# Last W1 products with the rounded half first, and batch norm statistics read from the PSUM banks

### Which function is being tuned?

```python
def _L1_gnn_ref(features, A, W1, b1, g1, be1, W2, b2, g2, be2):
    def _batchnorm(x, gamma, beta):
        mu = jnp.mean(x, axis=0)
        var = jnp.var(x, axis=0)
        return (x - mu) * jax.lax.rsqrt(var + EPS) * gamma + beta
    ...
    agg = jnp.einsum('nm,bmd->bnd', A_hat, features)
    x = agg.reshape(-1, d)                                  # 8192 rows, d = 128
    h = jax.nn.relu(_batchnorm(x @ W1.T + b1, g1, be1))     # 256 columns
    out = h @ W2.T + b2                                     # 128 columns
    out = _batchnorm(out, g2, be2)
    return out.reshape(b, n, -1)
...
x = x + _L0_gnn_ref(h, adj, ...)      # two graph convolutions and four LSTMs
h = jnp.maximum(_layernorm(x, axis=-1), 0.0)
x = x + _L1_gnn_ref(h, adj, ...)
```

### Which lines change?

The last graph's W1 products are ordered by chunk: for both halves of the columns first the two matmuls that need only the rounded aggregate (`agg_hi`), then the one with `agg_lo`. They go to four banks. VectorE takes `bn_stats` from the banks, without the bias, and adds the bias to the means of those four entries; ScalarE's copies to SBUF follow behind. While the last aggregate is under way, 14 of the 16 entries of each half are combined into one 3-number entry, so that the final `bn_aggr` reads 15 numbers in place of 96. The second batch norm gets its statistics from the banks as well, ahead of the bias addition, with the first 14 entries combined after the 14th product. In the factors, -gamma times the mean is computed while GpSimd takes the power; two dependent steps remain in place of three, and none of them waits on a semaphore between them.

```diff
@@ -61,6 +61,19 @@
 
 FIRST_CONSTS, CONSTS, CONSTS_SET = 3, 15, 5
 EARLY_TILES = 4
+
+
+
+
+EACH_STATS, PART_STATS = 6, 3
+COMBINED = B * NC - NC
+FIRST_STATS = COMBINED * EACH_STATS
+ALL_STATS = FIRST_STATS + PART_STATS + NC * EACH_STATS
+
+
+def stats_entry(n):
+    at = n * EACH_STATS + (PART_STATS if n >= COMBINED else 0)
+    return slice(at, at + EACH_STATS)
 
 
 SPILLED = B // 2
@@ -225,14 +238,15 @@
         diag = place("diag", [P, NT])
         deg = place("deg", [P, 3, NT])
         dinv = place("dinv", [P, NT])
-        hstats = place("hstats", [P, 2, B * NC, 6])
-        zstats = place("zstats", [P, B * NC, 6])
+        hstats = place("hstats", [P, 2, ALL_STATS])
+        zstats = place("zstats", [P, 1, ALL_STATS])
         bnm = place("bnm", [P, 2, 2])
         bnv = place("bnv", [P, 2])
         bnr = place("bnr", [P, 2])
         bns = place("bns", [P, 2])
         bnt = place("bnt", [P, 2])
         bnu = place("bnu", [P, 2])
+        bnn = place("bnn", [P, 2])
         assert at[0] <= nc.sbuf_usable_end, (at[0], nc.sbuf_usable_end)
         kept_hidden = {B - 4: hb, B - 3: hid_over_h2, B - 2: hid_over_y, B - 1: last_hid}
 
@@ -253,6 +267,7 @@
 
             return (small + small if front is None else acc + [gate_ps[FORGET], small[0]])[n]
 
+        last_hid_bank = acc + small
 
         def is_last(g):
             return g.loop is None and g.base == B - 1
@@ -479,6 +494,13 @@
                                          ACT.Relu)
                     t += rows * n
                 ins.then_inc(h2_ready, 1)
+
+            def last_hidden_set(g):
+
+                for n in range(4):
+                    act.wait_ge(hid_stats, g.count(4, n + 1))
+                    act.activation(hidden_piece(g, n), last_hid_bank[n][:, :], ACT.Identity,
+                                   bias=bn1[:, 0, n % 2:n % 2 + 1]).then_inc(hid_set, 1)
 
             def hidden(g, n, front):
                 m = n % 2
@@ -528,8 +550,7 @@
                     hidden(late, 1, front)
                     hidden(late, 2, front)
                     hidden(late, 3, front)
-                    for n in range(4):
-                        hidden(ended, n, front)
+                    last_hidden_set(ended)
             periods(act, stage)
 
             act.wait_ge(bn1_ready, 1)
@@ -764,7 +785,20 @@
                     dve.wait_ge(hid_set, g.count(4, n + 1))
                     fence(n)
                     at = g.base * NC + c if g.loop is None else g.loop * NC + (g.base * NC + c)
-                    dve.bn_stats(hstats[:, m, at, :], hidden_piece(g, n)).then_inc(hid_stats, 1)
+                    entries = hstats[:, m, 0:FIRST_STATS].rearrange("p (n s) -> p n s", s=EACH_STATS)
+                    dve.bn_stats(entries[:, at, :], hidden_piece(g, n)).then_inc(hid_stats, 1)
+
+            def last_hidden_stats(g):
+
+                for n in range(4):
+                    c, m = n // 2, n % 2
+                    dve.wait_ge(hid_ps, g.count(4, n + 1))
+                    fence(n)
+                    dve.bn_stats(hstats[:, m, stats_entry(COMBINED + c)], last_hid_bank[n][:, :]).then_inc(hid_stats, 1)
+                dve.wait_ge(hid_stats, 4 * B)
+                means = hstats[:, :, FIRST_STATS + PART_STATS:].rearrange("p m (n s) -> p m n s", s=PART_STATS)[:, :, :, 1]
+                dve.tensor_tensor(means, means, bn1[:, 0, :].unsqueeze(2).broadcast_to([P, 2, 2 * NC]),
+                                  ALU.add).then_inc(bn_own, 1)
 
             def split_weights():
                 split(w1_stage, w1_hi[:, :], w1_lo[:, :], w1_hi_set, 1, w1_split)
@@ -775,6 +809,18 @@
                     dve.wait_ge(w_hi_ready, n + 1)
                     dve.tensor_tensor(lo, stage_, hi.bitcast(F32), ALU.subtract).then_inc(w_lo_ready, 1)
                 dve.wait_ge(w_lo_ready, 2 * MAX_SKIP - 1)
+
+            def first_combined(all_stats, weights, own):
+
+                w = all_stats.shape[1]
+                for m in range(w):
+                    ins = dve.bn_aggr(all_stats[:, m, FIRST_STATS + 1:FIRST_STATS + PART_STATS], all_stats[:, m, 0:FIRST_STATS])
+                ins.then_inc(bn_own, 1)
+                dve.memset(all_stats[:, :, FIRST_STATS:FIRST_STATS + 1], float(COMBINED * CH))
+                dve.tensor_scalar(bnn[:, 0:w], weights[:, 1, :], -1.0, None, ALU.mult)
+                dve.wait_ge(bn_own, own + 1)
+                squares = all_stats[:, :, FIRST_STATS + 2]
+                dve.tensor_scalar(squares, squares, float(COMBINED * CH), None, ALU.mult).then_inc(bn_own, 1)
 
             def stage(coming, front, lstm, ended, back, late):
                 start = front is not None and front.loop is None and front.base == 0
@@ -837,35 +883,45 @@
                     last_features(ended, late)
                     hidden_stats(late)
                     scaled_aggregate(ended, 0)
+                    dve.wait_ge(hid_stats, 4 * (B - 1))
+                    first_combined(hstats, bn1, 0)
                     scaled_aggregate(ended, 1)
-                    hidden_stats(ended)
+                    last_hidden_stats(ended)
             periods(dve, stage)
 
-            def batchnorm(which, all_stats, weights, ready):
-
-                w = len(all_stats)
+            def batchnorm(which, all_stats, weights, own, ready):
+                w = all_stats.shape[1]
+                dve.wait_ge(bn_own, own)
                 for m in range(w):
-                    ins = dve.bn_aggr(bnm[:, m, :], all_stats[m])
+                    ins = dve.bn_aggr(bnm[:, m, :], all_stats[:, m, FIRST_STATS:])
                 ins.then_inc(bn_own, 1)
-                dve.wait_ge(bn_own, 3 * which + 1)
+                dve.wait_ge(bn_own, own + 1)
                 dve.tensor_scalar(bnv[:, :], bnm[:, :, 1], EPS, None, ALU.add).then_inc(bn_step, 1)
+                if which == 0:
+                    dve.tensor_tensor(bnu[:, :], bnm[:, :, 0], bnn[:, :], ALU.mult).then_inc(bn_own, 1)
+                else:
+
+                    dve.scalar_tensor_tensor(out=bnu[:, 0:1], in0=bnm[:, 0:1, 0], scalar=weights[:, 0, 0:1], in1=bnn[:, 0:1],
+                                             op0=ALU.add, op1=ALU.mult).then_inc(bn_own, 1)
+                dve.wait_ge(bn_own, own + 2)
                 dve.wait_ge(bn_rstd, which + 1)
-                dve.tensor_tensor(bns[:, 0:w], bnr[:, 0:w], weights[:, 1, :], ALU.mult).then_inc(bn_own, 1)
-                dve.wait_ge(bn_own, 3 * which + 2)
-                dve.tensor_tensor(bnu[:, 0:w], bnm[:, 0:w, 0], bns[:, 0:w], ALU.mult).then_inc(bn_own, 1)
-                dve.wait_ge(bn_own, 3 * which + 3)
-                dve.tensor_tensor(bnt[:, 0:w], weights[:, 2, :], bnu[:, 0:w], ALU.subtract).then_inc(ready, 1)
-
-            dve.wait_ge(hid_stats, 4 * B)
-            batchnorm(0, [hstats[:, m, :, :].rearrange("p n s -> p (n s)") for m in range(2)], bn1, bn1_ready)
+                dve.tensor_tensor(bns[:, 0:w], bnr[:, 0:w], weights[:, 1, :], ALU.mult)
+                for m in range(w):
+                    ins = dve.scalar_tensor_tensor(out=bnt[:, m:m + 1], in0=bnr[:, m:m + 1], scalar=bnu[:, m:m + 1],
+                                                   in1=weights[:, 2, m:m + 1], op0=ALU.mult, op1=ALU.add)
+                ins.then_inc(ready, 1)
+
+            batchnorm(0, hstats[:, :, :], bn1, 3, bn1_ready)
             for n in range(B * NC):
                 dve.wait_ge(z_ps, n + 1)
+                dve.bn_stats(zstats[:, 0, stats_entry(n)], gate_ps[n % 4][:, :]).then_inc(z_stats, 1)
                 piece = z[:, W2_ORDER[n // NC], (n % NC) * CH:(n % NC + 1) * CH]
                 dve.tensor_scalar(piece, gate_ps[n % 4][:, :], bn2[:, 0, 0:1], None, ALU.add).then_inc(z_set, 1)
-                dve.wait_ge(z_set, n + 1)
-                dve.bn_stats(zstats[:, n, :], piece).then_inc(z_stats, 1)
+                if n == COMBINED - 1:
+                    dve.wait_ge(z_stats, COMBINED)
+                    first_combined(zstats, bn2, 5)
             dve.wait_ge(z_stats, B * NC)
-            batchnorm(1, [zstats[:, :, :].rearrange("p n s -> p (n s)")], bn2, bn2_ready)
+            batchnorm(1, zstats[:, :, :], bn2, 7, bn2_ready)
 
             with dve.Fori(0, B // 2) as i:
                 pair = Graph(0, i)
@@ -1049,6 +1105,21 @@
                                      stop=n == NT - 1)
                 if NT - 1 in tiles:
                     last.then_inc(rowsum_ps, 1)
+
+            def last_hidden(g, c):
+
+                of_chunk = slice(c * CH, (c + 1) * CH)
+                pe.wait_ge(agg_hi_set, g.count(NC, c + 1))
+                pe.wait_ge(agg_scaled, g.count(NC, 0))
+                pe.wait_ge(hid_set, g.count(4, 0))
+                for m in range(2):
+                    for n, part in enumerate((w1_hi, w1_lo)):
+                        pe.matmul(last_hid_bank[2 * c + m][:, :], part[:, m * P:(m + 1) * P], agg_hi[:, of_chunk],
+                                  start=n == 0, stop=False)
```

(9 more changed lines are left out.)

### What did one profiled run look like?

How to read it: one execution, slowest core, us unless ns; L and a number is a source line. 1 busy time by engine, 2 the same in 40 slices (tenths; PEclk the granted TensorE clock), 3 DMA queues, 4 the chain that set the end, 5 groups by cost and what they waited for, 6 DMA issues and landing times.

```text
span 709.4 us, 11779 instructions
## 1 busy us (share of the span) xinstructions
PE 671.4 (95%) x3860; PEld 587.2 (83%) x3860; DVE 507.9 (72%) x1353; ACT 327.2 (46%) x715; POOL 36.3 (5%) x46
## 2 busy tenths in 40 slices
PE   7988999799999999999999999999999999999975
PEld 7767888688898899988999899888988988878434
DVE  5866676777668776877687767876787477777675
ACT  5406445534354544454454554453545455432925
POOL 1010001010101010011001100110010001010000
PEclk9999999899999999999999999999999999999997
DMA  8740000000000000001000100010000000003308
GB/s 310 201 101 1 1 1 0 1 1 1 1 0 1 30 31 1 1 14 48 0 0 0 59 0 0 0 59 0 1 1 1 1 0 1 1 1 94 144 0 237
DMA packets 25561, 23.95 MB, mean 34 GB/s; under 512 B 2224, under 2 KB 19504, under 8 KB 25520
## 3 DMA queue, kind: packets, MB, share of 16 engines
q1 hardware_dynamic: 23360, 22.81, 9.9%
q10 hardware_dynamic: 2160, 0.61, 0.4%
HBM read 15.03 MB, written 8.39 MB: 33 GB/s over the span
## 4 chain that ended last, share of the span: by engine, by line
PE 75%; DVE 12%; issue 7%; ACT 3%; DMA 1%; POOL 1%; DVEq 0%; POOLq 0%; SPq 0%; ACTq 0%
PE bank L960 12%; PE bank L945 12%; PE bank L883 11%; PE bank L946 11%; PE bank L885 11%; PE bank L884 11%; PE bank L911 3%; PE bank L938 2%; DVE rec L675 1%; ACT cell_tanh L454 1%; DVE unsplit L698 1%; ACT gate L449 1%; DVE norm L587 1%; PE bank L954 1%; DVE cell L664 1%
## 5 line engine op out<-in xcount | busy, mean ns | idle before, releaser
L449 ACT ACTIVATE gate<-bank,bias 128x258 f32<-128x258 f32 (+1 forms) x392 | 171.5, 504 | 203.1 <-PE bank L885 202.3
L883 PE MATMUL bank<-state_hi,wih_hi 128*128 128x258 f32 (+1 forms) x392 | 122.3, 312 | 9.4 <-DVE state_lo L562 5.8
L884 PE MATMUL bank<-state_lo,wih_hi 128*128 128x258 f32 (+1 forms) x392 | 118.2, 302 | 0.0
L885 PE MATMUL bank<-state_hi,wih_lo 128*128 128x258 f32 (+1 forms) x392 | 118.2, 302 | 0.0
L945 PE MATMUL bank<-adj_hi,y_hi 128*128 128x512 f32 x256 | 101.6, 397 | 1.4 <-DVE y_hi L560 1.4
L946 PE MATMUL bank<-adj_lo,y_hi 128*128 128x512 f32 x256 | 100.9, 394 | 0.0
L675 DVE TENSOR_TENSOR rec<-gate,cell_tanh 128x258 f32<-128x258 f32 (+1 forms) x104 | 48.8, 470 | 54.5 <-ACT cell_tanh L454 54.5
L883 PEld LDWEIGHTS bank<-state_hi,wih_hi 128*128 128x128 f32 x392 | 74.5, 190 | 14.8 <-DVE state_lo L562 7.0
L454 ACT ACTIVATE cell_tanh<-cell 128x258 f32<-128x258 f32 (+1 forms) x112 | 50.5, 451 | 68.9 <-DVE cell L664 48.2
L884 PEld LDWEIGHTS bank<-state_lo,wih_hi 128*128 128x128 f32 x392 | 74.8, 191 | 2.9 <-issue 0.2
L885 PEld LDWEIGHTS bank<-state_hi,wih_lo 128*128 128x128 f32 x392 | 74.5, 190 | 0.0
(11 more groups left out here) (150 smaller groups left out, 1157.4 us busy)
## 6 DMA issues: line engine op xcount, KB each, us to landing
hidden_scratch<-hb SPq DMA_DIRECT2D x16, 256.0 KB, 2.0
hidden<-hidden_scratch SPq DMA_DIRECT2D x4, 1024.0 KB, 9.5
out_dram<-xa SPq DMA_DIRECT2D x16, 256.0 KB, 3.0
xa<-adj_t_dram SPq DMA_DIRECT2D x7, 512.0 KB, 9.0
xa<-x_dram SPq DMA_DIRECT2D x7, 512.0 KB, 7.2
xa<-x_dram SPq DMA_DIRECT2D x2, 256.0 KB, 4.8
h<-adj_t_dram SPq DMA_DIRECT2D x1, 512.0 KB, 10.8
whh_first_stage<-whh_t_dram SPq DMA_DIRECT2D x2, 256.0 KB, 11.0
```

Of the source, the lines that this page charges most:

```text
L449: act.activation(gate[:, q, st.own], gate_ps[q][:, 0:n], ACT.Tanh if q == CELL else ACT.Sigmoid, bias=bias[:, (st.p - 1) * GATES + q:(st.p ...
L883: pe.matmul(bank, a_hi, b_hi, start=first, stop=False)
L884: pe.matmul(bank, a_hi, b_lo, start=False, stop=False)
L885: return pe.matmul(bank, a_lo, b_hi, start=False, stop=last)
```

### How fast was the old version?

| | |
|---|---|
| time, median of 3 | 709.04 us (708.86 to 709.55) |
| the profiled execution: its own time, and the span of its instructions | 711.38 us, 709.4 us |
| TensorE busy, share of the span | 671.4 us, 95% |
| VectorE busy | 507.9 us, 72% |
| ScalarE busy | 327.2 us, 46% |
| GpSimd busy | 36.3 us, 5% |
| mean granted clock of TensorE | 0.983 |
| first and last W2 product's bias addition on VectorE begin at | 660.34 us, 686.18 us |
| output stores: size of each, first issue to landing | 256 KB, 3.0 us |

### Did it help?

New time over old: 0.9968, so close to no change.

| | before | after |
|---|---|---|
| time, median of 20 runs each | 708.88 us (707.35 to 711.61) | 706.75 us (705.33 to 708.65) |
| ratio, 95% interval | | 0.9968 (0.9956 to 0.9980) |
| profiled execution: its own time, span | 711.38, 709.4 us | 706.21, 704.3 us |

What follows compares the result with a forecast made beforehand. Two serial stretches at the end set the output's start: each batch norm waits for the last graph, all behind it for the batch norm. Gains of 1.35 and 0.5 us, together 1.85, give 707.2 us, range 706.5 to 708.2.

Steps and rivals of the forecast that it cites:

- W2 products: Batch norm 2: combination after the 14th product costs about 0.9 us, mostly absorbed by VectorE's spare time; 0.1 to 0.3 us delay remains.
- last four statistics end earlier: Batch norm 1: four matmuls run during the split, no copy is waited for, VectorE works back to back; gain 0.5 to 0.7 us.
- final aggregates of batch norm 1 shorter: Batch norm 1: two aggregates over 15 numbers take 0.3 to 0.4 us in place of 1.04 over 96; gain 0.7 us.
- bias added to the means: Batch norm 1: adding the bias to the means costs 0.2 us more.
- factors of batch norm 1: Batch norm 1: the factors, 656.87 to 657.42 before, drop to about 0.3 us; gain 0.25 us.
- final aggregate of batch norm 2: Batch norm 2: the last aggregate drops from 0.59 to 0.2 us.
- factors of batch norm 2: Batch norm 2: the factors lose 0.3 us.
- forecast delay: Batch norm 2: 0.1 to 0.3 us of the combination after the 14th W2 product remains as delay.
- The way to slower: Statistics read from a bank take 1.0 us instead of 0.69, VectorE paces the W2 products; about 709.8 us; chance of slower 0.05.

### Why was the prediction right, and which terms were off?

The prediction said 707.2 us, faster by 1.85 us against the three runs of before, with 1.35 us gained ahead of the first batch norm and 0.5 us around the second. Measured were medians of 708.88 and 706.75 us, ratio 0.9968 (0.9956 to 0.9980), and in the profiles 1.28 us at the first relu and another 0.80 us until the output begins. The total came this close in part because two errors offset each other: the factors gained 0.31 us less than forecast, and the W2 products 0.35 to 0.55 us more.

The main cause: at either batch norm all that follows waits for a short chain of VectorE and GpSimd, and the change takes work of VectorE off that chain. Counted from the start of VectorE's last scaling of the aggregate, just ahead of the changed stretch, the first relu comes 6.43 us later in place of 7.71, the output 38.05 in place of 40.13, and the end of the span 57.47 in place of 59.66. The largest single part is the combination of 14 of 16 statistics in advance: with it undone in both batch norms the first relu came 0.74 us later and the second batch norm took 0.36 us more, together 1.10 of the 2.08 us.

Term by term, in us (a gain is positive; the first row counts from that scaling, "W2 products" is the stretch from VectorE's start on the first of them to the final aggregate, and "from the variance" is from the addition of the small constant to it):

| step of the prediction | forecast | measured | from |
|---|---|---|---|
| last four statistics end earlier | 0.5 to 0.7 | 0.69 | 5.04 to 4.35 |
| final aggregates of batch norm 1 shorter | 0.7 | 0.74 | 1.04 to 0.30 |
| bias added to the means | -0.2 | -0.20 | 0.04 to 0.24 between the last statistics and the aggregate |
| factors of batch norm 1 | 0.25 | 0.06 | 1.56 to 1.50 from the variance to the first relu |
| W2 products | -0.1 to -0.3 | 0.25 | 27.35 to 27.10 |
| final aggregate of batch norm 2 | 0.4 | 0.38 | 0.59 to 0.21 |
| factors of batch norm 2 | 0.3 | 0.18 | 1.56 to 1.38 from the variance to the first output |

- The statistics. The size was right, but the prediction named two reasons, the matmuls that run during the split and the copy that is not waited for, and only the second one counts here. With the old order of the matmuls put back and the banks kept, the fourth statistics ended at 4.35 us all the same. With the copies put back and the new order kept they ended at 4.71; with both as before, which is the kernel before and has two banks in place of four, at 5.04. The two banks held nothing up there: TensorE began the fourth product 0.23 us after the last matmul of the third, its usual step. So the order is worth 0.33 us as long as ScalarE's copy stands between the matmuls and the statistics, and nothing once it does not: VectorE then has two pieces of 0.62 us each to work on while TensorE finishes the other two, and is itself what the end waits for.

- The W2 products. The prediction let VectorE lose 0.1 to 0.3 us to the combination after the 14th product; 0.25 us were gained. It counted the semaphore wait that goes as a bit more spare time, and not as a shorter end. With the statistics first and no wait between the two reads of a bank, a product takes VectorE 1.26 us in place of 1.51, and the last product's share of that lies on the path: 0.25 us. Of these, 0.17 us are gained between the two operations (0.78 to 0.61 us from start to start) and 0.08 at the aggregate, which waits for the statistics alone and now follows the bias addition after 0.65 us, where it followed the statistics after 0.73. The combination was also put too high, at 0.9 us, and took 0.63. With idle time of 0.37 us per product in place of 0.24, the next two products hide all of it. With the statistics behind the bias addition again, that stretch took 27.44 us: the 0.25 us came back, and 0.09 us of the combination showed. So the forecast delay was near right, at its lower end, for the old order of the two operations; the shorter end is what it left out.

- The factors. Forecast were 0.55 us for both batch norms and measured 0.24. The two or three small operations behind GpSimd's power did get shorter (from 0.55 us to 0.42 and 0.29 from the first one's start to the last one's end), but the two fused ones took 0.34 us together, 0.21 alone, against 0.16 for the plain ones, and the first operation began 0.10 us after the end of the power, where it began 0.03 after it before. After the change that operation stands behind two waits in place of one, the first for VectorE's own product; whether this is why it starts later is not shown, and no run undid the new factors alone.

- The way to slower, statistics that take 1.0 us off a bank, did not come about (the prediction gives 709.8 us for it without a sum): from a bank they take 0.69 to 0.70 us, from SBUF 0.69. The Trainium skill ("Perfetto Trace Analysis", section "Optimizing Scalar/DVE Operations") gives VectorE an overhead of about 125 ns per instruction on PSUM against 60 on SBUF. The trace does not show that for these statistics: both follow one another every 0.62 us.

- The wait between two operations of VectorE. A bias addition is followed after 0.79 us by statistics that wait for it (680.54 to 681.33 with the statistics of z put back behind it), and after 0.65 us by an aggregate that does not wait for it (682.60 to 683.25 after the change). Statistics are followed after 0.73 us by an aggregate that waits for them (681.33 to 682.06 in the former run), and after 0.61 us by a bias addition that waits for nothing (683.47 to 684.08 there). So behind the same operation the step with a wait is 0.12 to 0.14 us longer. The Trainium skill ("VectorE: DVE Perf Modes", section "The DRAIN you can't avoid") states, from a measurement of eight copies in a row, that a semaphore after each "costs nothing extra". These traces do not agree: without a wait the second operation begins 0.08 to 0.09 us before the first is over, and the measurement decides. What share of the 0.12 to 0.14 us is the semaphore's, and what share the need to have the first one's result, no run separates.

### What carries over to other kernels?

At a reduction over everything, count what is left to do once the last piece has arrived, and move the rest ahead into idle time: 14 of 16 entries combined early were worth 1.10 us of 2.08 here and cost nothing, since the engine had spare time at both places (1.66 us of idle time were left ahead of the last scaling, and the W2 stretch took 27.10 us with and without the combination). Before an earlier start of one engine is credited, look at what the next one is doing at that moment: an order of matmuls that saves 0.33 us behind a copy saves none when the consumer is still busy with the pieces before. Where two operations of VectorE read the same source, let both read it instead of chaining the second to the first's output: the chain's wait lies on the path at the last piece.

### What did the runs show that was not expected?

- A delay can be worked off before the end: after the combination VectorE did the next piece with no idle time, 0.17 us late, and the one after that on time. With the statistics of z behind the bias addition, two products on end with no wait for TensorE between them follow at 1.38 us (682.70 to 684.08) in place of the 1.51 that a single one takes, which is why 0.09 us of the delay showed and not more.
- The time up to the changed stretch scatters by more than the change is worth: the last scaling began anywhere from 646.83 to 649.74 us in six traces whose code up to that point does the same work but for the layout of the statistics and the small combination just before it, and the spread was already there when GpSimd began its `veps` near 300 us, from 299.01 to 302.12 us. Differences of tenths of a us were only to be had by counting from an event just ahead of the change; so counted, stretches up to the first output that an experiment left alone agreed within 0.01 us between runs.
